# Attention by pairs of heads: projecting each half of the context in its own accumulator banks, and adding the heads in other slots

**Profile.** One profiled execution on the slowest core, in us unless ns is written; L12 is line 12 of the kernel. 1 busy time (PEld: TensorE's weight loads), 2 busy tenths in 40 slices (PEclk: granted clock), 3 DMA queues, 4 the chain that ended last, 5 costly groups with the idle time before them and its releaser, 6 DMA issues.

```text
span 1410.1 us, 22214 instructions
## 1 busy us (share of the span) xinstructions
PE 1245.3 (88%) x6759; PEld 953.6 (68%) x6760; DVE 1112.8 (79%) x2023; ACT 1105.1 (78%) x1004; POOL 306.7 (22%) x321
## 2 busy tenths in 40 slices
PE   2899999999999999999999999999994329999970
PEld 1577777777777776777777777777673328888860
DVE  6888888888889888988888888888897883343438
ACT  5998989999989889889898989888980226666645
POOL 6400000001010110101010101011012455666644
PEclk9999999999999999999999999999997559999995
DMA  7511112332111222222212322111204001111125
GB/s 176 155 31 31 30 30 33 71 73 33 30 31 30 35 60 65 36 42 36 41 33 32 88 33 33 30 33 30 34 4 179 23 6 42 46 46 47 47 60 154
DMA packets 45887, 72.92 MB, mean 52 GB/s; under 512 B 11696, under 2 KB 32304, under 8 KB 45328
## 3 DMA queue, kind: packets, MB, share of 16 engines
q1 hardware_dynamic: 41296, 63.02, 21.5%
q0 software_dynamic: 4544, 9.32, 2.3%
HBM read 25.70 MB, written 11.99 MB: 27 GB/s over the span
## 4 chain that ended last, share of the span: by engine, by line
PE 65%; DVE 15%; issue 10%; ACT 7%; POOL 1%; DVEq 1%; DMA 0%; SPq 0%; ACTq 0%
PE ps_acc L653 26%; PE ps_acc L660 12%; PE ps_s L834 7%; PE ps_s L615 5%; DVE acc L1076 5%; PE ps_acc L822 4%; PE ps_acc L675 4%; ACT e_full L923 4%; ACT e_hi L929 2%; PE ps_acc L815 2%; DVE e_hi L1174 1%; DVE acc L1031 1%; DVE tile_hot L1304 1%; DVE stats L1021 1%; DVE z_t L1302 1%
## 5 line engine op out<-in xcount | busy, mean ns | idle before, releaser
L1184 DVE TENSOR_TENSOR e_lo<-e_full,e_hi 128x2048 fp32r<-128x2048 f32 x256 | 586.9, 2292 | 99.1 <-ACT e_hi L929 94.0
L923 ACT ACTIVATE e_full<-ps_s 128x2048 f32<-128x2048 f32 x256 | 481.3, 1880 | 96.7 <-PE ps_s L615 92.9
L653 PE MATMUL ps_acc<-e_hi,val_hi 128*128 128x512 f32 x1024 | 431.1, 421 | 23.4 <-DVE acc L1076 23.2
L653 PE MATMUL ps_acc<-e_hi,val_lo 128*128 128x512 f32 x1024 | 404.9, 395 | 0.0
L929 ACT ACTIVATE e_hi<-e_full 128x1536 fp32r<-128x1536 f32 x256 | 380.9, 1488 | 10.1
L660 PE MATMUL ps_acc<-e_lo,val_hi 128*128 128x512 f32 x1024 | 278.1, 393 | 0.0
L653 PEld LDWEIGHTS ps_acc<-e_hi,val_hi 128*128 128x128 f32 x1024 | 192.8, 188 | 116.3 <-issue 46.3
L660 PEld LDWEIGHTS ps_acc<-e_lo,val_hi 128*128 128x128 f32 x1024 | 192.4, 188 | 45.4
L653 PEld LDWEIGHTS ps_acc<-e_hi,val_lo 128*128 128x128 f32 x1024 | 193.6, 189 | 34.6
L1076 DVE SCALAR_TENSOR_TENSOR acc<-ps_acc,z_inv,acc 128x128 f32 (+1 forms) x496 | 139.7, 344 | 11.9 <-DVE z_inv L1069 8.3
L615 PE MATMUL ps_s<-stack_r,stack_l 32*128 32x512 f32 x1024 | 130.9, 499 | 10.6 <-ACT e_full L923 8.2
(11 more groups left out here) (190 smaller groups left out, 1190.4 us busy)
## 6 DMA issues: line engine op xcount, KB each, us to landing
stack_l<-xt SPq DMA_DIRECT2D x256, 64.0 KB, 2.4
stack_r<-xt SPq DMA_DIRECT2D x256, 64.0 KB, 2.5
gu_raw<-gu_w SPq DMA_DIRECT2D x1, 4096.0 KB, 12.8
val_hi<-xn_dram SPq DMA_DIRECT2D x6, 512.0 KB, 3.4
val_lo<-xn_dram SPq DMA_DIRECT2D x6, 512.0 KB, 4.4
x_sb<-x SPq DMA_DIRECT2D x4, 512.0 KB, 5.8
xn_dram<-e_hi SPq DMA_DIRECT2D x4, 512.0 KB, 4.6
down_sb<-down_w SPq DMA_DIRECT2D x1, 2048.0 KB, 17.3
```

Of the source, the lines that this page charges most:

```text
L653: pe.matmul(ps_acc[half][:, head, :], v[par][:, s, :], e_hi[k % RING][:, u, :], start=(i == 0 and head not in begun), stop=False)
L923: act.activation(e_full[:, k % 2], ps_s[:], ACT.Exp, scale=SCALE).then_inc(exp_done, 1)
L1184: dve.tensor_tensor(lo[:], full, hi[:], ALU.subtract).then_inc(split_done, 1)
```

**Timings so far.**

| what | value |
|---|---|
| median of 3 executions | 1412.1 us (1411.98 to 1414.36) |
| the profiled execution's own time | 1411.98 us |
| its span | 1410.1 us |
| PE (TensorE matmul) busy | 1245.3 us, 88% |
| PEld (weight loads, beside PE) busy | 953.6 us, 68% |
| DVE (VectorE) busy | 1112.8 us, 79% |
| ACT (ScalarE) busy | 1105.1 us, 78% |
| POOL (GpSimd) busy | 306.7 us, 22% |

**Reference program.**

```python
def layernorm(x, eps=1e-5):                   # no gain or bias
    m = mean(x, -1); v = var(x, -1)
    return (x - m) / sqrt(v + eps)

def attention(x, weight):                     # x: 4 x 1024 x 128, weight: 2048 x 128
    y = x.reshape(b, t, 16, 8).transpose(0, 2, 1, 3)        # 16 heads of 8 channels
    attn = softmax(einsum('bhtk,bhsk->bhts', y, y) / sqrt(8), axis=-1)
    o = einsum('bhts,bsc->bhtc', attn, x)                   # values are all 128 channels
    return o.transpose(0, 2, 1, 3).reshape(b, t, 16 * 128) @ weight

def ffn(x):                                   # 4 x 1024 tokens, 8 experts, 2 chosen
    h = x + layer_norm(x, ln1_g, ln1_b) @ attn_w.T
    t = layer_norm(h, ln2_g, ln2_b)
    logits = t @ gate_w.T
    top_vals, top_idx = top_k(logits, 2); rw = softmax(top_vals)
    out = sum over the 2 chosen experts e of rw * ((silu(t @ gate_proj[e].T) * (t @ up_proj[e].T)) @ down_proj[e].T)
    return h + out

x = x + layernorm(attention(layernorm(x), weight))
x = x + layernorm(ffn(layernorm(x)))
```

**Patch.**

- The context of a half is projected into the banks that it came from, `ps_acc[half]`, one head at a time: half 0 after the products of groups 4 and 5 of its own pair, half 1 after those of groups 0 and 1 of the next pair.
- The additions move to slots 1 (half 0) and 5 (half 1) of the next pair. They stand between the rounding of `e_hi` and the subtraction for `e_lo`; the reciprocal of the sums stands ahead of the rounding.
- The first context product of each half waits for the additions of the same half of the previous pair.
- The row products share one bank, `ps_acc[0][:, 1]`. They are issued at group 5 in place of 6, ScalarE reads them right after the exponential of slot 0 in place of after slot 1's rounding, and the projection of the second head waits for that.
- The last pair is projected like the others, in place of into `ps_s`. The clearing of `acc` stands earlier on GpSimd, and the sum of the weights at slot 1 in place of 4.

The diff, without blank lines and without the removal of the three `acc` lines from `more_constants`:

```diff
@@ -487,6 +488,9 @@
             def fold_weights():
                 pool.wait_ge(w_loaded, 32)
                 pool.tensor_tensor(w_all[:], w_all[:], w_last, ALU.subtract).then_inc(w_less_last, 1)
+                pool.wait_ge(xn_lo_ready, NB)
+                pool.wait_ge(xt_psum, NB)
+                pool.memset(acc[:], 0.0).then_inc(const_ready, 1)
                 pool.wait_ge(w_summed, 1)
                 pool.tensor_scalar(w_mean[:], w_mean[:], 1.0 / C, None, ALU.mult).then_inc(w_folded, 1)
                 pool.wait_ge(w_folded, 1)
@@ -621,29 +622,15 @@
                 g = 16 * it + 8 * par + k
                 half, i = k // 4, k % 4
-                if i == 0 and half == 0:
-                    need(pe, ctx_ready, 2 * (2 * it + par - 1) + 1)
-                if i == 0 and half == 1:
-                    need(pe, head_added, 4 * (2 * it + par))
+                if i == 0:
+                    need(pe, head_added, 4 * (2 * it + par - 1) + 2 * half + 2)
                 if k == 0:
                     if par == 1:
                         pe.wait_ge(val_loaded[par], NVAL * (it // IPB + 1))
                     elif low >= IPB:
                         pe.wait_ge(val_loaded[par], NVAL * (it // IPB))
-                    if par == 1:
-                        if (m := item(it, low, 5)) is not None:
-                            need(pe, mix_t_ready, m + 1)
-                        if (m := item(it, low, 7)) is not None:
-                            need(pe, logits_copied, m + 1)
-                    else:
-                        if (m := item(it, low, 6)) is not None:
-                            need(pe, mix_copied, m + 1)
-                        if (m := item(it, low, 7)) is not None:
-                            need(pe, gate_t_ready, m + 1)
                 need(pe, hi_act, g + 1)
                 need(pe, hi_dve, g + 1)
                 begun = set()
@@ -664,37 +651,38 @@
             def head_weights(it, par, head):
                 return w_all[:, bass.ds((it % IPB) * 4 + 2 * par + head, 1), :].rearrange("p a n -> p (a n)")
-            def project(it, par, half):
+            def project(it, par, half, head):
                 p = 2 * it + par
                 need(pe, w_folded, 3)
-                need(pe, ctx_ready, 2 * p + 2)
-                need(pe, head_added, 4 * p + 2 * half)
-                for head in range(2):
-                    for n in range(4):
-                        last = pe.matmul(ps_acc[1][:, head, n * P:(n + 1) * P], ctx_t[:, head, half, n * P:(n + 1) * P],
-                                         head_weights(it, par, head), start=True, stop=True)
+                need(pe, ctx_ready, 2 * p + half + 1)
+                for n in range(4):
+                    last = pe.matmul(ps_acc[half][:, head, n * P:(n + 1) * P], ctx_t[:, head, half, n * P:(n + 1) * P],
+                                     head_weights(it, par, head), start=True, stop=True)
                 last.then_inc(proj_ready, 1)
+            def row_bank_free(it, low, par):
+                if par == 0:
+                    if (m := item(it, low, 5)) is not None:
+                        need(pe, mix_t_ready, m + 1)
+                    if (m := item(it, low, 7)) is not None:
+                        need(pe, logits_copied, m + 1)
+                else:
+                    if (m := item(it, low, 5)) is not None:
+                        need(pe, mix_copied, m + 1)
+                    if (m := item(it, low, 6)) is not None:
+                        need(pe, gate_t_ready, m + 1)
             def transposed(psum, src, count):
                 for n in range(count):
                     last = pe.transpose(psum[:, n * P:(n + 1) * P], src[:, n, :], ident[:])
                 return last
-            def project_last(half):
-                p = NPAIR - 1
-                pe.wait_ge(exp_done, 8 * NPAIR)
-                pe.wait_ge(ctx_ready, 2 * p + 1 + half)
-                for head in range(2):
-                    for n in range(4):
-                        last = pe.matmul(ps_s[:, 2 * half + head, n * P:(n + 1) * P], ctx_t[:, head, half, n * P:(n + 1) * P],
-                                         head_weights(ITERS - 1, 1, head), start=True, stop=True)
-                last.then_inc(proj_ready, 1)
             def row_work(it, low, par):
-                mix_bank, gate_bank = ps_acc[0][:, 0, :], ps_acc[0][:, 1, :]
+                mix_bank, gate_bank = ps_acc[0][:, 1, 0:RB * P], ps_acc[0][:, 1, RB * P:]
                 need(pe, ctx_ready, 2 * (2 * it + par) + 1)
                 if (m := item(it, low, 5)) is not None:
                     if par == 0:
@@ -724,18 +712,21 @@
                     for k in range(GROUPS):
                         if not (low == ITERS - 1 and par == 1 and k + AHEAD >= GROUPS):
                             scores(it, par, k + AHEAD)
-                        if k == 6:
+                        if k == 5:
                             row_work(it, low, par)
                         weighted(it, low, par, k)
-                        if k in (0, 2) and not (low == 0 and par == 0):
-                            project(*prev, k // 2)
-                        if low == ITERS - 1 and par == 1 and k == 6:
-                            project_last(0)
+                        if k in (0, 1) and not (low == 0 and par == 0):
+                            project(*prev, 1, k)
+                        if k in (4, 5):
+                            if k == 5:
+                                row_bank_free(it, low, par)
+                            project(it, par, 0, k - 4)
             for k in range(AHEAD):
                 scores(0, 0, k)
             each_iteration(pe, iteration, ITERS - 1)
-            project_last(1)
+            for head in range(2):
+                project(ITERS - 1, 1, 1, head)
             tail_logits = ps_acc[1][:, 1, :]
@@ -879,7 +870,7 @@
                 p = 2 * it + par
                 need(act, pv_done, 8 * p + 4 * half + 4)
-                need(act, proj_ready, 2 * (p - 1) + half + 1)
+                need(act, proj_ready, 4 * (p - 1) + 2 * half + 2)
                 if isinstance(p, int) and p == 0 and half == 0:
                     act.wait_ge(w_less_last, 1)
                 act.activation(ctx_t[:, :, half, :], ps_acc[half][:], ACT.Copy).then_inc(ctx_ready, 1)
@@ -893,21 +884,21 @@
                     if (m := item(it, low, 5)) is not None:
                         need(act, mix_t_psum, m + 1)
                         need(act, mix_psum, m)
-                        act.activation(mix_t[:], ps_acc[0][:, 0, 0:RB * P], ACT.Identity, bias=ln_sb[:, 1:2], scale=ln_sb[:, 0:1]
+                        act.activation(mix_t[:], ps_acc[0][:, 1, 0:RB * P], ACT.Identity, bias=ln_sb[:, 1:2], scale=ln_sb[:, 0:1]
                                        ).then_inc(mix_t_ready, 1)
                     if (m := item(it, low, 7)) is not None:
-                        act.activation(item_rows(logits, m), ps_acc[0][:, 1, 0:RB * E].rearrange("p (n e) -> p n e", e=E),
+                        act.activation(item_rows(logits, m), ps_acc[0][:, 1, RB * P:RB * P + RB * E].rearrange("p (n e) -> p n e", e=E),
                                        ACT.Copy).then_inc(logits_copied, 1)
                 else:
+                    if (m := item(it, low, 7)) is not None:
+                        need(act, gate_t_psum, m + 1)
                     if (m := item(it, low, 6)) is not None:
                         need(act, mix_psum, m + 1)
                         need(act, gate_step, N_GATE * (m - 1) + 1)
-                        act.activation(mix_sb[:], ps_acc[0][:, 0, 0:RB * P].rearrange("p (n c) -> p n c", c=C), ACT.Copy
+                        act.activation(mix_sb[:], ps_acc[0][:, 1, 0:RB * P].rearrange("p (n c) -> p n c", c=C), ACT.Copy
                                        ).then_inc(mix_copied, 1)
                     if (m := item(it, low, 7)) is not None:
-                        need(act, gate_t_psum, m + 1)
-                        act.activation(gate_t[:], ps_acc[0][:, 1, 0:RB * P], ACT.Identity, bias=ln_sb[:, 3:4],
+                        act.activation(gate_t[:], ps_acc[0][:, 1, RB * P:], ACT.Identity, bias=ln_sb[:, 3:4],
                                        scale=ln_sb[:, 2:3]).then_inc(gate_t_ready, 1)
             act.wait_ge(small_loaded, 48)
@@ -921,6 +912,8 @@
                         need(act, split_done, g - 1)
                         need(act, scores_ready, g + 1)
                         act.activation(e_full[:, k % 2], ps_s[:], ACT.Exp, scale=SCALE).then_inc(exp_done, 1)
+                        if k == 0:
+                            row_work(it, low, par)
                         if low == 0 and par == 0:
                             staging_free(act, k)
@@ -928,18 +921,14 @@
                         need(act, pv_done, g - RING + 1)
                         act.activation(e_hi[k % RING][:, 0:ACT_UNITS, :], e_full[:, k % 2, 0:ACT_UNITS, :], ACT.Copy
```

(37 more changed lines are left out.)

**After the run.** New time over old: 0.9828, so faster.

| | before | after |
|---|---|---|
| median of 5 executions | 1412.8 us | 1388.95 us (1387.9 to 1389.05) |
| ratio, 95% interval | | 0.9828 (0.9814 to 0.9842) |
| span of the profiled execution | 1410.1 us | 1387.1 us |

The change makes the kernel 23.9 us faster. That is inside the range of the prediction, and 12 us short of its centre.

A forecast was written before the change was run, and what follows sets the result against it. The prediction took the attention loop to be bound by PE, busy 392.47 of 400.00 us. Its one nonzero term, 31 x 1.14 = 35 us, came off 1412 to give 1377 us, 8 times in 10 between 1371 and 1391.

The forecast's parts named there:

- The additions run late on VectorE, and their end sets TensorE's wait: Second half's first context product waits until the previous pair's heads are added out of its banks, late on DVE; 1.14 us each.
- One wait per pair of 1.14 us, in 31 pairs, 35 us: Weight load ahead of the second half's first context product: 28.4 us in 25 waits, taken as 31 x 1.14 saved.
- Start and tail at zero: Before and after the attention loop: the change was counted as costing or gaining nothing, 0 us.
- Splitting the projections costs nothing and the delayed subtraction does no harm: Attention loop: nothing counted for extra switches; low exponentials delayed about 2.7 us in two slots per pair, consumed three groups later.
- The rival, exponentials held back by late subtractions: Attention loop: PE idles about 1 us in each of 62 slots, 62 us back against 35, 1439 us; chance of slower 0.04.

**Why the prediction was right in direction and 12 us off in size.**

**What the 24 us are.** The main cause is one wait of TensorE. Before, the additions of a pair's second half ended too late on VectorE, and TensorE's context product of group 4, which overwrites the same banks, waited for them: 0.82 us per pair on average, 24.5 us over the pairs 2 to 31. In the changed kernel that wait is gone, and TensorE is busy 400.00 of 400.00 us between 200 and 600 us, against 392.47 before.

**The additions run late on VectorE, and their end sets TensorE's wait: right.** The kernel before, with six of the eight additions of each first half left out (1.55 us less at slot 3) and a reduction of 1.75 us put at slot 1, took 1392.2 us in place of 1412.3: as much work, the same banks, and most of the wait gone. With the additions behind the subtraction in the changed kernel it took 1483.6 us, since scores, exponential, rounding, subtraction and additions then take 8.61 us, and TensorE reaches the product after 7.28.

**One wait per pair of 1.14 us, in 31 pairs, 35 us: the term that was mis-sized.** It measured 25.4 us, 24.5 in pairs 2 to 31 and 0.9 in pair 32, for two reasons. The row that it was read from counts the whole pause of the weight load, of which 0.25 us stands at that place in the changed kernel too, so the wait was 0.89 us in those rows. TensorE's matmuls had a smaller row of their own in the same view of the kernel before:

```profile
PE ps_acc L653 <- DVE acc L1076: 20.6, 21, 1.4
```

And 200 to 1000 us is not the loop: the wait was 0.16 us in pairs 2 to 9, where VectorE has no row work yet, and 1.16 us in pairs 16 to 31. The two waits of TensorE that the prediction quoted from a timeline, 0.84 and 1.32 us, are both from the middle of the loop. The pause makes up 7.8 of the 10 us of this term (31 x 0.25), the uneven waits the rest.

**Start and tail at zero: wrong by about 3 us.** The clearing of the sums was moved up on GpSimd beside VectorE's first rounding, which then took 4.45 us in place of 1.00 and ended 0.3 us after the clearing. With the clearing put back alone, the rounding took 1.00 us again and the kernel 1386.55 us in place of 1388.95. In the Trainium skill, SBUF — State Buffer, section "SBUF: two separate sides", VectorE's two-port copies and GpSimd share a port pair under an exclusive lock, held for a whole instruction. The trace agrees: the second rounding, of the same size, took 0.42 us with GpSimd idle, and the first ended 0.3 us after GpSimd's work in both kernels. In all, the scores issued ahead of group 4 of the first pair came 3.7 us later, and 1.3 us of waits behind them in that pair fell away. The projection of the first half, 1.78 us, is now done in the first pair, which only moves it. The sum over the spans: 24.8 us gained in pairs 2 to 31 (0.83 x 30) and 0.9 in pair 32, 2.3 lost in the start and 0.5 behind the last context product, which makes 22.9 of the 23.0 us measured.

**Splitting the projections costs nothing and the delayed subtraction does no harm: right, with one row misread.** Four projections of one head take 3.56 us per pair, as two of two heads did, and TensorE does not wait for ScalarE to free the row products' bank. The subtraction of slot 5 ended at 526.36 us and the exponential that needs it started at 527.24; in no pair from 2 to 31 was this margin under 0.5 us. The prediction took VectorE's idle time of 1.06 us ahead of one subtraction as the room for the additions, but that one stands at slot 3. At slot 5 of the kernel before VectorE had no idle time in either of the two pairs that the timeline shows, and the room there came from moving the first additions away. The additions end about 2 us ahead of the product, where the prediction said several.

**The rival, exponentials held back by late subtractions: real, but not here.** It was given as 1439 us. In the kernel before, with the second additions moved ahead of the subtraction and nothing else, it did happen, at a smaller size: half the gain was lost to it, 1399.9 us. The runs point to two things that let the changed kernel escape it together. The two sets of additions are four slots apart in place of two, so slot 5 starts on time. And the second half is projected by group 1, so the additions never wait for it; with the same relief at slot 3, the second additions ahead of the subtraction and the projection left at group 2, VectorE waited for it 26 times, 33.1 us in all, and the kernel took 1392.8 us. That kernel and the one with the relief alone (1392.2 us) keep 0.2 us of wait per pair, 6 us over the loop, which the changed kernel does not have; it gives part of that back at its start. No run moved the projections alone, so what they are worth by themselves is not shown. The changed kernel with both heads projected at once took 1392.0 us, so splitting them by head is worth about 3 us.

**What to carry to other kernels.**

When the engine that sets the time waits once per period for a small job of another engine, look at what that job stands behind in its own queue, and add up the chain from the first event it hangs on. It must fit into what the waiting engine does meanwhile, and being behind one more dependent step can cost more than that step's duration. Spread the small jobs evenly over the period, and move what feeds them early enough. To size such a wait, take off the pause that is there anyway (read the matmuls' row and not the weight loads'), and look at early and late periods, not only at the middle of the loop.

**What was not expected of the hardware.**

VectorE's first rounding in the changed kernel started at 34.46 us, while GpSimd's subtraction of the weights ran (30.66 to 35.18 us). It was not served when that ended. GpSimd's clearing began at 35.12 and ran to 38.63, and the rounding ended at 38.91. Work queued back to back on GpSimd passed a VectorE copy that had already been waiting. Two more kernels with the clearing at that place show the same, with 4.44 and 4.43 us. In the kernel before, with no clearing behind the subtraction (30.60 to 35.12 us), the same copy ended at 35.41, 0.3 us after it.
